# LN2's centred input from a product with a centred output projection, with new orders, loads, rings and table sets

## The chip, the cores and the metric

The kernel runs on the 8 cores of one Trainium2 chip. Each core computes 8 of the 64 sequences, in two groups of four, and no core talks to another. A time is the device time in microseconds (us) of one execution, that of the slowest core.

## The reference

Two layers follow each other on x (64 sequences of 64 positions, 256 channels). The first is a cross attention with an MLP, the second a recurrent block (an RWKV-like time mix and a channel mix). With the arguments left out:

```python
# layer 0: latents = x, context = ctx; 16 heads of 16; keys are context and x together
q  = latents @ q_w;  kv = concat([ctx, latents]) @ kv_w
a  = softmax(where(mask, q k / 16, -inf)) v
y  = rmsnorm(a @ out_w + latents)
x  = gelu(y @ mlp_w1) @ mlp_w2 + b2 + latents
# layer 1: 32 heads of 8
xa = ln1(x);  sx = shifted(xa) - xa
xm = xa + sx * (maa + tanh((xa + sx * maa_x) @ maa_w1) @ maa_w2)      # five mixes
r, k, v, g = xm @ Wr, xm @ Wk, xm @ Wv, silu(xm @ Wg);  w = exp(-exp(td + tanh(xm @ td_w1) @ td_w2))
s  = a_t + w_t * s;  out_t = r_t (u * a_t + s),  a_t = k_t v_t        # a scan over 64 positions
og = groupnorm(out) * g
x1 = x + og @ Wo.T
xc = ln2(x1);  sx2 = shifted(xc) - xc
out = x1 + sigmoid((xc + sx2 * fr) @ Wfr.T) * (relu((xc + sx2 * fk) @ Wfk.T) ** 2 @ Wfv.T)
```

A layer norm subtracts the mean over the 256 channels and scales by the root of the variance. Channels lie on the partitions here (two halves of 128), so a sum over channels is a matrix product.

## The kernel before, in words

A group is a tile of 256 columns (four sequences of 64 positions) in two halves of 128 channels. The two groups, 0 and 1, run staggered: while one is in attention, the other is in its MLP or its scans. Five engines run lists of named pieces, `0:ex3` being piece ex3 of group 0. The lists (`PE_ORDER`, `ACT_ORDER`, `DVE_ORDER`, `POOL_ORDER`, `SP_ORDER`) are written out by hand and each engine executes its list strictly in order, waiting on semaphores that other engines raise. `BANKS` says in which of the eight PSUM banks each product lies. `WARM` puts products of a matrix of ones (L451) ahead of a piece, whose results nobody reads.

Pieces that matter below. Attention: q, k0, k1, v0, v1 (projections, L441, L466, L473), sc0 and sc1 (scores, L507, with the mask added at L511, four banks each), mx (row maxima, DVE L946), ex (exponentials, ACT L743), pn (normalising, POOL L1137), tr (transposes), va (values), at (L961), o, and y, rms, lna, yn for the RMS norm (DVE L972, L981). MLP: w0 to w3 and c0 to c3 (L560), x1. LN1: hm0, mean0, ct0, sq0, hv0, var0, lnr0, nm0. Time mix: maa, xp, x4, tm (DVE), xm (POOL L1147), V, K, R, G, td1, td2. Scans: eight per group, with vb (values to banks), f (initial states, ACT L842), kv (L1071), st (the scan, DVE L1078), rs (POOL L1166, reads rr and st), ga (sum over heads). Then sum, cen, gsq, gvar, lng, gn and og: the group norm, in two column halves 1 and 2.

LN2 works on halves too. O1 multiplies og by Wo; res1 adds x1 (DVE L1110) and gives x2; hm1 adds the two channel halves of x2 (L995); mean1 multiplies that sum by a matrix of 1/256 (L446); ct1 subtracts the mean (L1003); then sq1, hv1, var1, lnr1, nm1 (L1020), sx1, xk1 and xr1, the products fk1, fr1 and fv1, relu1, sg1 and fin1, and store1. row0 and row1 (ACT L793, L799) put the first column of the shifted input in place after a small transfer `st_sb`.

At the start SP alone issues every transfer, in the order of `SP_ORDER`: h of group 0, weights q, s0 twice, weights k, vec, mats, mask (one row spread over 128 partitions), weights v, h of group 1, and the rest. `fold0` to `fold3` (DVE L920 to L941) scale weights once.

## Time and profile before

| what | value |
|---|---|
| three runs | 167.52, 167.61, 168.78 us |
| median | 167.61 us |
| profiled execution, its own time | 168.94 us |
| its span on the slowest core (core 1) | 167.1 us |
| spans of the eight cores | 161.8, 167.1, 162.1, 166.4, 166.2, 161.5, 162.2, 164.4 us |
| PE busy on core 1 | 147.6 us (88%), of which 13.1 us on products of ones |
| DVE, ACT, POOL busy on core 1 | 98.2, 97.2, 51.0 us |

The span runs from the first to the last instruction of a core. The profile's rows are of core 1 unless they say otherwise. PE's busy time is near the span, but an average hides that PE, DVE, ACT and POOL take turns in setting the pace. The mean granted clock differs from core to core.

### The profile page before, as it was taken

How to read it: one execution, taken by the hardware profiler on the slowest of the kernel's cores; microseconds unless marked ns; L12 is line 12 of the kernel's file. 1: busy time of each engine (PE TensorE's matmuls, PEld its weight loads, DVE VectorE, ACT ScalarE, POOL GpSimd, SP SyncE). 2: the span in 40 equal slices, each digit the busy share in tenths (PEclk: the TensorE clock that was granted, in tenths of full speed). 3: DMA queues.
4: the chain of work that ended last, by engine and by line, in shares of the span. 5: the costliest groups of instructions: out<-in, count | busy, mean ns of one | idle time of the engine just before them, and what ended most of it. 6: DMA issues, size and time to landing. Idle time of an engine off the chain costs nothing.

```text
span 167.1 us, 2914 instructions; the slowest of 8 cores (161.5 to 167.1 us)
## 1 busy us (share of the span) xinstructions
PE 147.6 (88%) x1040; PEld 106.4 (64%) x1040; DVE 98.2 (59%) x213; ACT 97.2 (58%) x295; POOL 51.0 (31%) x52
## 2 busy tenths in 40 slices
PE   7986998989989999899999988769995949999691
PEld 2634666878868888588787663437452417698490
DVE  0100549437585222633056299999898996797833
ACT  3070499979969953559122895107314905589680
POOL 1000072812704400000044409579859550000000
PEclk9997799999999999999999999999999995699999
DMA  5989999400000000000000000000000000001102
GB/s 142 194 117 316 338 345 287 165 4 1 1 6 0 0 4 2 0 0 0 4 0 0 0 0 4 0 0 0 4 0 2 0 2 0 0 6 31 31 0 63
DMA packets 5006, 8.65 MB, mean 52 GB/s; under 512 B 1344, under 2 KB 3584, under 8 KB 4864
## 3 DMA queue, kind: packets, MB, share of 16 engines
q1 hardware_dynamic: 4992, 8.47, 17.9%
q8 instruction: 8, 0.13, 0.4%
q14 instruction: 6, 0.05, 0.1%
HBM read 7.94 MB, written 0.52 MB: 51 GB/s over the span
## 4 chain that ended last, share of the span: by engine, by line
PE 50%; DVE 14%; ACT 14%; POOL 7%; issue 6%; DMA 5%; SPq 2%; DVEq 0%; ACTq 0%; POOLq 0%
PE psum L441 18%; PE psum L560 9%; DMA w_sb<-W 5%; ACT probs L743 5%; PE psum L473 4%; PE psum L521 3%; POOL rs L1166 3%; PE psum L507 3%; POOL xm L1147 3%; DVE st L1078 3%; PE psum L446 2%; ACT L710 2%; PE psum L533 2%; DVE psum L1071 2%; POOL z L1153 2%
## 5 line engine op out<-in xcount | busy, mean ns | idle before, releaser
L1137 POOL TENSOR_TENSOR probs<-probs,rsum 128x512 f32<-128x512 f32 x16 | 16.6, 1042 | 39.4 <-DVE rsum L951 39.4
L743 ACT ACTIVATE probs<-psum,neg_max 128x128 f32<-128x128 f32 x64 | 23.0, 444 | 3.7 <-DVE neg_max L946 3.7
L1166 POOL TENSOR_TENSOR rs<-st,rr 128x512 f32<-128x512 f32 x16 | 20.1, 1272 | 11.9 <-ACT rr L704 7.0
L1147 POOL TENSOR_TENSOR xm<-tmp,xs 128x512 f32<-128x512 f32 x10 | 11.6, 1181 | 31.7 <-DVE tmp L1059 29.5
L1078 DVE TENSOR_TENSOR_SCAN st<-decay,psum 128x512 f32<-128x512 f32 x16 | 19.0, 1207 | 0.2
L743 ACT ACTIVATION_READ_ACCUMULATOR probs<-psum,neg_max 128x1 f32 x64 | 17.7, 285 | 0.0
L441 PE MATMUL psum<-xm,w_sb 128*128 128x256 f32 x64 | 15.3, 387 | 1.1 <-POOL xm L1147 1.0
L946 DVE TENSOR_REDUCE neg_max<-psum 128x4 f32<-128x512 f32 x16 | 10.2, 679 | 8.7 <-PE psum L511 8.7
L441 PE MATMUL psum<-y,w_sb 128*128 128x256 f32 x64 | 14.8, 382 | 0.5 <-DVE y L981 0.4
L560 PE MATMUL psum<-hid,w_sb 128*128 128x256 f32 x64 | 15.2, 385 | 0.1
L441 PEld LDWEIGHTS psum<-xm,w_sb 128*128 128x128 f32 x64 | 11.7, 190 | 5.4 <-POOL xm L1147 2.9
L710 ACT ACT_TABLE_LOAD x11 | 14.1, 1283 | 0.2
L451 PE MATMUL psum<-ones_bf 128*128 128x512 bf16 x44 | 13.1, 441 | 1.0 <-POOL ones_bf L1127 1.0
L441 PEld LDWEIGHTS psum<-y,w_sb 128*128 128x128 f32 x64 | 11.9, 190 | 2.7 <-issue 0.7
L560 PEld LDWEIGHTS psum<-hid,w_sb 128*128 128x128 f32 x64 | 11.8, 190 | 2.5 <-issue 1.0
L1071 DVE TENSOR_TENSOR psum<-psum,kk 128x504 f32<-128x504 f32 x16 | 10.3, 681 | 2.4 <-ACT psum L842 1.2
L1059 DVE SCALAR_TENSOR_TENSOR tmp<-psum,vec,sx 128x256 f32<-128x256 f32 x16 | 6.8, 475 | 6.5 <-PE psum L591 5.7
L446 PE MATMUL psum<-hsum,mats 128*128 128x128 f32 (+1 forms) x24 | 6.9, 377 | 4.0 <-DVE hsum L995 3.1
L473 PE MATMUL psum<-w_sb,h_sb 128*128 128x256 f32 x32 | 8.4, 409 | 2.0 <-DMA w_sb<-W 2.0
L451 PEld LDWEIGHTS psum<-ones_bf 128*128 128x128 bf16 x44 | 4.7, 111 | 7.3 <-issue 3.5
L521 PE MATMUL psum<-mats,probs 128*128 128x128 f32 x64 | 8.8, 276 | 0.2
L776 ACT ACTIVATE hid<-psum,vec 128x256 f32<-128x256 f32 x16 | 6.6, 472 | 3.8 <-PE psum L560 3.8
(129 smaller groups left out, 267.4 us busy)
## 6 DMA issues: line engine op xcount, KB each, us to landing
w_sb<-W SPq DMA_DIRECT2D x1, 1504.0 KB, 16.8
w_sb<-W SPq DMA_DIRECT2D x1, 1280.0 KB, 10.6
h_sb<-hT SPq DMA_DIRECT2D x2, 512.0 KB, 6.3
w_sb<-W SPq DMA_DIRECT2D x1, 1024.0 KB, 13.9
w_sb<-W SPq DMA_DIRECT2D x3, 256.0 KB, 5.2
w_sb<-W SPq DMA_DIRECT2D x1, 768.0 KB, 12.5
maa_sb<-MAA SPq DMA_DIRECT2D x1, 512.0 KB, 9.7
out<-x SPq DMA_DIRECT2D x4, 128.0 KB, 2.1
```

What stands on the lines that cost most here:

```text
L441: last = mm(to[:, n * width:(n + 1) * width], w(name, k, m * P, m * P + P), rhs[k], start=(k == 0), stop=(k == 1))
L451: mm(to, ones_bf[:, :], ones_bf[:, :].unsqueeze(1).broadcast_to([P, 4, P]), start=True, stop=True)
L473: last = mm(to[:, i * C:(i + 1) * C], h_sb[:, g, k, 2 * n + i, :], w("v", k), start=(k == 0), stop=(k == 1))
L521: last = nc.tensor.transpose(to[:, n * P:(n + 1) * P], probs[:, u % PROBS, n, :], mat("ident"))
L560: last = mm(to[:, m * T:(m + 1) * T], w2_sb[:, 2 * n + i, m * P:(m + 1) * P], hid[:, n % 2, i, :], start=(n == 0 and i == 0 and m == 0), s ...
L710: sc.preload_act_table_set(table)
L743: last = fn(probs[:, u % PROBS, n, :], bank(g, f"s{u}")[:, n * P:(n + 1) * P], ACT.Exp, bias=neg_max[:, u % PROBS, n:n + 1], accum_out=sum ...
L1071: tt(states(g, n)[:, :, 1:S], states(g, n)[:, :, 1:S], batches(flat(kk[g]))[:, :, 0:S - 1], ALU.mult).then_inc(kv_made.sem, 1)
L1078: nc.vector.tensor_tensor_scan(st[:, n % STATES, :], decay[g][:, :, :, :].rearrange("p h b s -> p (h b s)"), bank(g, f"b{n}"), 0.0, ALU.mu ...
L1137: tt(probs[:, u % PROBS, :, :], probs[:, u % PROBS, :, :], rsum[:, u % PROBS, :].unsqueeze(2).broadcast_to([P, 4, KEYS]), ALU.mult).then_i ...
L1147: tt(xm[:, k % XM, :, :].rearrange("p h (b s) -> p (h b) s", b=GB), tmp[:, k % TMP, :, :].rearrange("p h (b s) -> p (h b) s", b=GB), xs[0] ...
L1166: tt(rs[:, (RH * g + n) % RS, :], st[:, n % STATES, :], flat(rr[g]), ALU.mult).then_inc(rs_made.sem, 1)
```

## The change

- **Start.** ACT issues weights q and k itself, ahead of its first table load. SP issues h, then a mask of both groups to 4 partitions only (after POOL has filled the tile with zeros), vec, mats, one s0, weights v, st_sb for row1, h of group 1, W2, and the other weights. On PE the scores sc0 come ahead of v1 and v0. On ACT row1 of group 0 comes ahead of ex0.
- **LN2.** `fold4` makes Wo with its mean over the output channels taken out (`wo_c`). New pieces C1 and C2 multiply og by it; ct1 and ct2 add the centred x1 that LN1 made (`x1_c`, now kept for both groups). hm1, hm2, mean1 and mean2 are gone. O1 and O2 stay, for the final sum alone, so res1 and res2 may come late.
- **Rings.** rs has 6 buffers for 5, xm has 5 for 3.
- **Table sets.** A third set holds exp and tanh together; each function lists the sets that may serve it. ACT has 12 table loads in its program before and 12 after, at other places.
- **Orders, banks, WARM.** All lists are new. Products of ones fall from 44 to 30: 17 ahead of q as before, then 7 ahead of maa of group 1, 5 ahead of C1 of group 0 and 1 ahead of cen1 of group 1.

PE at the very start, before:

```order
L451 MATMUL psum<-ones_bf 128x512 x17
L441 MATMUL psum<-h_sb,w_sb 128x256 x4
L466 MATMUL psum<-h_sb,w_sb 128x512 x4
L473 MATMUL psum<-w_sb,h_sb 128x256 x4
L507 MATMUL psum<-kt,qt 128x128 x16
L511 MATMUL psum<-mask_b,ones_bf 128x4x64 x4
L466 MATMUL psum<-h_sb,w_sb 128x512 x2
L473 MATMUL psum<-w_sb,h_sb 128x256 x4
```

And now:

```order
L455 MATMUL psum<-ones_bf 128x512 x17
L445 MATMUL psum<-h_sb,w_sb 128x256 x4
L470 MATMUL psum<-h_sb,w_sb 128x512 x4
L511 MATMUL psum<-kt,qt 128x128 x16
L515 MATMUL psum<-mask_b,ones_bf 128x4x64 x4
L477 MATMUL psum<-w_sb,h_sb 128x256 x8
L511 MATMUL psum<-kt,qt 128x128 x16
```

The scores (L507, now L511) moved ahead of the products with the v weights (L473, now L477).

DVE in the attention of group 0, around the first `at` piece (L961, now L985), before:

```order
L916 TENSOR_SCALAR mask_b<-mask_i 128x256
L951 RECIPROCAL rsum<-sums 128x4
L961 SCALAR_TENSOR_TENSOR attn<-psum,vec,o_even 128x256
L956 COPY probs_t<-psum 128x512
L946 TENSOR_REDUCE neg_max<-psum 128x4
L956 COPY probs_t<-psum 128x512
L946 TENSOR_REDUCE neg_max<-psum 128x4
L951 RECIPROCAL rsum<-sums 128x4
L946 TENSOR_REDUCE neg_max<-psum 128x4 x2
```

And now, from the last transposes copied ahead of that piece:

```order
L980 COPY probs_t<-psum 128x512 x2
L949 TENSOR_SCALAR w_sb<-w_sb 128x256 x4
L951 TENSOR_TENSOR same<-mats 128x128
L956 TENSOR_REDUCE wo_mean<-w_sb 128x2
L958 TENSOR_SCALAR wo_mean<-wo_mean 128x2
L961 TENSOR_SCALAR wo_c<-w_sb,wo_mean 128x256 x2
L985 SCALAR_TENSOR_TENSOR attn<-psum,vec,o_even 128x256
L970 TENSOR_REDUCE neg_max<-psum 128x4
L985 SCALAR_TENSOR_TENSOR attn<-psum,vec,o_even 128x256
L970 TENSOR_REDUCE neg_max<-psum 128x4 x2
```

The scaling of weights (L949), `same` and the four rows of fold4 (L956 to L961) now stand ahead of both `attn` rows and the first maxima of group 1. Before, the scaling stood behind y.

PE around LN2 of group 0, before (L441 with og is O1, O2; L446 mean and var; L652 is ga):

```order
L672 MATMUL psum<-og,same 128x256
L652 MATMUL psum<-rs,heads 32x512 x4
L441 MATMUL psum<-og,w_sb 128x128 x4
L451 MATMUL psum<-ones_bf 128x512 x8
L446 MATMUL psum<-hsum,mats 128x128
L652 MATMUL psum<-rs,heads 32x512 x4
L441 MATMUL psum<-og,w_sb 128x128 x4
L446 MATMUL psum<-hsum,mats 128x128 x2
```

And now (L684 is C2, then C1):

```order
L676 MATMUL psum<-og,same 128x256 x2
L656 MATMUL psum<-rs,heads 32x512 x4
L662 MATMUL psum<-z,bonus_w 128x256 x2
L445 MATMUL psum<-og,w_sb 128x128 x8
L684 MATMUL psum<-og,wo_c 128x128 x4
L455 MATMUL psum<-ones_bf 128x512 x5
L684 MATMUL psum<-og,wo_c 128x128 x4
L656 MATMUL psum<-rs,heads 32x512 x4
L450 MATMUL psum<-hsum,mats 128x128 x2
```

Two means are gone, four blocks of products with og stand where two stood, and five products of ones for eight.

```diff
-PROBS, RS, XM, TMP, STATES = 4, 5, 3, 2, 4
+PROBS, RS, XM, TMP, STATES = 4, 6, 5, 2, 4
...
-LEARNT, SQUASHED = "natural_log_exp_and_others", "gelu_apprx_tanh_and_others"
-TABLES = {"ex": LEARNT, "lna": LEARNT, "lnr": LEARNT, "lng": LEARNT, "e": LEARNT, "decay": LEARNT,
-          "ge": SQUASHED, "th": SQUASHED, "tw": SQUASHED, "G": SQUASHED, "sg": SQUASHED}
+ROOTS, SQUASHED, MIXED = "natural_log_exp_and_others", "gelu_apprx_tanh_and_others", "exp_and_others"
+TABLES = {"ex": (ROOTS, MIXED), "lna": (ROOTS,), "lnr": (ROOTS,), "lng": (ROOTS,), "e": (MIXED, ROOTS), "decay": (MIXED, ROOTS),
+          "ge": (SQUASHED,), "th": (MIXED, SQUASHED), "tw": (MIXED, SQUASHED), "G": (MIXED, SQUASHED), "sg": (SQUASHED, MIXED)}
...
-SP_ORDER = """0:h 0:loadq 0:s0 1:s0 0:loadk 0:loadc 0:mask 0:loadv 1:h 0:loadm 0:loado 0:loadf 1:mask 0:loadw 0:row0 0:loadr 0:row1 1:row0 1:row1 0:store1 0:store2
-WARM = {(0, "q"): 17, (0, "mean0"): 2, (0, "vb1"): 2, (0, "coef"): 5, (1, "maa"): 2, (0, "mean1"): 8, (0, "var2"): 2, (1, "var2"): 6}
+POOL_ORDER = """0:pn0 0:pn1 0:pn2 0:pn3 0:pn4 0:pn5 0:pn6 0:pn7 1:pn0 1:pn1 1:pn2 1:pn3 1:pn4 1:pn5 1:pn6 1:pn7 0:xm0 0:xm1 0:xm2 0:xm3 0:xm4 0:rk 0:rs0 0:rs1 0:rs2
+SP_ORDER = """0:h 0:mask 0:loadx 0:loadc 1:s0 0:loadv 0:row1 1:h 0:loadw 0:loadr 0:loado 0:row0 0:loadm 0:loadf 0:s0 1:row1 1:row0 0:store1 0:store2 1:store1
+WARM = {(0, "q"): 17, (1, "maa"): 7, (0, "C1"): 5, (1, "cen1"): 1}
...
         h_sb = sb("h_sb", [P, GROUPS, HALVES, GB, KEYS])
-        mask_i = sb("mask_i", [P, GB, S], i32)
-        mask_b = sb("mask_b", [P, GB, S], bf16)
+        mask_i = sb("mask_i", [P, GROUPS, GB, S], i32)
...
         s0_sb = sb("s0_sb", [P, GROUPS, RH, HALVES, GB])
-        xc = [sb(f"xc{n}", [P, HALVES, T]) for n in range(2)]
+        x1_c = sb("x1_c", [P, GROUPS, HALVES, T])
+        xn = sb("xn", [P, HALVES, T])
+        x2_c = sb("x2_c", [P, HALVES, T])
...
-                    wait(sp, mask_made, g, 0)
-                    sp.dma_start(mask_i[:, :, :].rearrange("p b s -> p (b s)"), maskT[g, :].partition_broadcast(P)).then_inc(mask_in.sem, 16)
+                    sp.wait_ge(blank.sem, 1)
+                    sp.dma_start(mask_i[0:P:P // PAIRS, :, :, :].rearrange("p g b s -> p (g b s)"),
+                                 maskT[:, :].rearrange("g t -> (g t)").partition_broadcast(PAIRS)).then_inc(mask_in.sem, 16)
...
-                    wait(pe, mask_made, g, 1)
+                    pe.wait_ge(mask_made.sem, 1)
...
                     last.then_inc(filled_by(g, "c") if n == 3 else mixed.sem, 1)
-                elif piece in ("mean0", "mean1", "mean2"):
-                    n = int(piece[-1])
+                elif piece == "mean0":
...
                     mm(bank_rows(g, piece), same8[:, :], rows_of(gsq, i), start=True, stop=True).then_inc(filled_by(g, piece), 1)
+                elif piece in ("C1", "C2"):
+                    i = int(piece[-1])
+                    wait(pe, og_made[i], g, 1)
+                    pe.wait_ge(folded.sem, FOLDS + 4)
+                    to = opened(g, piece)
+                    for m in range(HALVES):
+                        for k in range(HALVES):
+                            last = mm(to[:, m * TH:(m + 1) * TH], wo_c[:, k, m * P:(m + 1) * P], og[:, k, COLS[i]], start=(k == 0), stop=(k == 1))
+                    last.then_inc(filled_by(g, piece), 1)
...
             fn = nc.scalar.activation
-            loaded = [LEARNT]
-            sc.preload_act_table_set(LEARNT)
+            loaded = [ROOTS]
+            load_weights(sc, 0)
...
             def piece_of(g, piece):
-                table = TABLES.get(piece.rstrip("0123456789"))
-                if table and table != loaded[0]:
-                    loaded[0] = table
-                    sc.preload_act_table_set(table)
+                sets = TABLES.get(piece.rstrip("0123456789"))
+                if sets and loaded[0] not in sets:
...
                         wait(sc, fin_made[i], g, 0)
-                    taken(sc, g, f"mean{i}")
-                    fn(rows_of(sq[n], i), rows_of(xc[n], i), ACT.Square).then_inc(sq_made[i].sem, 1)
+                    taken(sc, g, ("mean0", "C1", "C2")[i])
+                    fn(rows_of(sq[n], i), x1_c[:, g, :, :] if i == 0 else rows_of(x2_c, i), ACT.Square).then_inc(sq_made[i].sem, 1)
...
                 if piece == "mask":
-
-                    ready(ve, g - 1, "s7")
-                    wait(ve, mask_in, g, 16)
-                    ts(mask_b[:, :, :], mask_i[:, :, :], 0, NEG, ALU.is_equal, ALU.mult).then_inc(mask_made.sem, 1)
+                    ve.wait_ge(blank.sem, 1)
+                    ve.wait_ge(mask_in.sem, 16)
+                    ts(mask_b[:, :, :, :], mask_i[:, :, :, :], 0, NEG, ALU.is_equal, ALU.mult).then_inc(mask_made.sem, 1)
...
                     ve.wait_ge(folded.sem, FOLDS)
+                elif piece == "fold4":
+                    ve.wait_ge(folded.sem, FOLDS)
+                    lo, hi = W_COLS["Wo"]
+                    nc.vector.tensor_reduce(wo_mean[:, :], w_sb[:, :, lo:hi], AX.X, ALU.add).then_inc(folded.sem, 1)
+                    ve.wait_ge(folded.sem, FOLDS + 1)
+                    ts(wo_mean[:, :], wo_mean[:, :], 1.0 / C, None, ALU.mult).then_inc(folded.sem, 1)
+                    ve.wait_ge(folded.sem, FOLDS + 2)
+                    for k in range(HALVES):
+                        ts(wo_c[:, k, :], w("Wo", k), wo_mean[:, k:k + 1], None, ALU.subtract).then_inc(folded.sem, 1)
...
                     last.then_inc(freed_by(g, "c"), 1)
-                elif piece in ("hm0", "hm1", "hm2"):
+                elif piece == "hm0":
+                    ready(ve, g - 1, "var0")
+
+                    taken(ve, g, "c")
+                    tt(hsum[0][:, :], x1[:, g, 0, :], x1[:, g, 1, :], ALU.add).then_inc(hm_made[0].sem, 1)
+                elif piece == "ct0":
+                    ready(ve, g, "mean0")
+                    tt(x1_c[:, g, :, :], x1[:, g, :, :], both(bank(g, "mean0")[:, 0:T]), ALU.subtract).then_inc(freed_by(g, "mean0"), 1)
+                elif piece in ("ct1", "ct2"):
+                    i = int(piece[-1])
+                    wait(ve, xs_made[i], g, 0)
+                    ready(ve, g - 1, f"fv{i}")
+                    ready(ve, g, f"C{i}")
+                    tt(rows_of(x2_c, i), bank_rows(g, f"C{i}"), x1_c[:, g, :, COLS[i]], ALU.add).then_inc(freed_by(g, f"C{i}"), 1)
+                elif piece in ("hv0", "hv1", "hv2"):
                     i = int(piece[-1])
                     n = min(i, 1)
-                    ready(ve, g - 1, f"var{i}")
-
-                    taken(ve, g, ("c", "O1", "O2")[i])
-                    src = (x1, x2)[n]
-                    tt(hsum[n][:, COLS[i]], src[:, g, 0, COLS[i]], src[:, g, 1, COLS[i]], ALU.add).then_inc(hm_made[i].sem, 1)
-                elif piece in ("ct0", "ct1", "ct2"):
-                    i = int(piece[-1])
-                    n = min(i, 1)
-                    wait(ve, xs_made[i], g, 0)
-                    if n == 1:
-                        ready(ve, g - 1, f"fv{i}")
-                    ready(ve, g, f"mean{i}")
-                    tt(rows_of(xc[n], i), (x1, x2)[n][:, g, :, COLS[i]], both(bank(g, f"mean{i}")[:, 0:COLS[i].stop - COLS[i].start]),
-                       ALU.subtract).then_inc(freed_by(g, f"mean{i}"), 1)
-                elif piece in ("hv0", "hv1", "hv2"):
-                    i = int(piece[-1])
-                    n = min(i, 1)
-                    ready(ve, g, f"mean{i}")
+                    if i == 0:
+                        ready(ve, g, "mean0")
+                    else:
+                        ready(ve, g - 1, f"var{i}")
                     wait(ve, sq_made[i], g, 1)
                     tt(hsum[n][:, COLS[i]], sq[n][:, 0, COLS[i]], sq[n][:, 1, COLS[i]], ALU.add).then_inc(hv_made[i].sem, 1)
                 elif piece == "nm0":
+                    wait(ve, xs_made[0], g, 0)
                     wait(ve, rstd_made[0], g, 1)
-                    tt(xc[0][:, :, :], xc[0][:, :, :], both(r_rs[0][:, :]), ALU.mult).then_inc(scaled[0].sem, 1)
...
 
+                    taken(ve, g, f"O{i}")
                     taken(ve, g, f"fv{i}")
                     tt(x2[:, g, :, COLS[i]], x2[:, g, :, COLS[i]], rows_of(ft, i), ALU.add).then_inc(fin_made[i].sem, 1)
...
             po.memset(ones_bf[:, :], 1.0).then_inc(fills.sem, 1)
+            po.memset(mask_i[:, :, :, :], 0).then_inc(blank.sem, 1)
```

## Rows read from the trace of the kernel before

**Rows 1.** Spans and mean granted TensorE clock of three cores.
```profile
core 1: 167.1 us, clock 0.969
core 2: 162.1 us, clock 1.000
...
core 5: 161.5 us, clock 1.000
```

**Rows 2.** Timeline, core 1, start (start us, us, engine line operation, [idle before <- releaser]).
```profile
6.54 1.91 PE L441 MATMUL psum<-h_sb,w_sb 128*128 128x256 f32 x8
...
11.97 0.69 ACT L730 ACTIVATE kt<-psum,vec 128x512 f32<-128x512 f32 x1 [0.90 <-PE psum L466]
...
13.91 2.72 PE L473 MATMUL psum<-w_sb,h_sb 128*128 128x256 f32 x8 [2.03 <-DMA w_sb<-W]
...
18.75 2.48 DVE L946 TENSOR_REDUCE neg_max<-psum 128x4 f32<-128x512 f32 x4 [6.08 <-PE psum L511]
```

**Rows 3.** The same stretch on core 5.
```profile
12.25 0.69 ACT L730 ACTIVATE kt<-psum,vec 128x512 f32<-128x512 f32 x1 [0.82 <-PE psum L466]
...
13.81 1.17 PE L507 MATMUL psum<-kt,qt 32*128 32x128 f32 x32
...
15.11 2.48 DVE L946 TENSOR_REDUCE neg_max<-psum 128x4 f32<-128x512 f32 x4 [4.54 <-PE psum L511]
```

**Rows 4.** The first projection on core 2.
```profile
7.50 1.89 PE L441 MATMUL psum<-h_sb,w_sb 128*128 128x256 f32 x8
```

**Rows 5.** Page and list of DMA issues, core 1 (KB each, us to landing).
```profile
GB/s 142 194 117 316 338 345 287 165 4 1 1 6 0 0 4 2 0 0 0 4 0 0 0 0 4 0 0 0 4 0 2 0 2 0 0 6 31 31 0 63
...
w_sb<-W SPq DMA_DIRECT2D x1, 1504.0 KB, 16.8
...
st_sb<-stT SPq DMA_DIRECT2D x4, 4.0 KB, 7.8
```

**Rows 6.** Timeline, PE, core 1, end of attention.
```profile
49.51 5.42 PE L441 MATMUL psum<-y,w_sb 128*128 128x256 f32 x24 [0.43 <-DVE y L981]
```

**Rows 7.** Timeline, ACT and DVE, core 1, the same stretch.
```profile
37.74 0.37 ACT L743 ACTIVATE probs<-psum,neg_max 128x128 f32<-128x128 f32 x1 [1.08 <-DVE neg_max L946]
...
46.45 0.89 DVE L934 TENSOR_SCALAR w_sb<-w_sb 128x256 f32<-128x256 f32 x4
```

**Rows 8.** Timeline, core 1, MLP to first scans: PE, ACT, POOL.
```profile
70.81 1.99 PE L441 MATMUL psum<-y,w_sb 128*128 128x256 f32 x8
...
91.88 1.28 ACT L710 ACT_TABLE_LOAD   x1
...
91.31 2.31 POOL L1147 TENSOR_TENSOR xm<-tmp,xs 128x512 f32<-128x512 f32 x2 [2.17 <-PE psum L441]
```

**Rows 9.** Timeline, DVE, core 1, scans of group 1 and what follows.
```profile
118.40 1.28 DVE L1071 TENSOR_TENSOR psum<-psum,kk 128x504 f32<-128x504 f32 x2 [0.73 <-ACT psum L842]
...
132.48 2.32 DVE L1078 TENSOR_TENSOR_SCAN st<-decay,psum 128x512 f32<-128x512 f32 x2
...
140.64 0.42 DVE L1090 TENSOR_TENSOR gt<-psum,gt 128x256 f32<-128x256 f32 x1
```

**Rows 10.** Timeline, PE, core 1, LN2 of group 0.
```profile
131.43 1.16 PE L441 MATMUL psum<-og,w_sb 128*128 128x128 f32 x8
132.43 1.89 PE L451 MATMUL psum<-ones_bf 128*128 128x512 bf16 x8
136.45 0.49 PE L446 MATMUL psum<-hsum,mats 128*128 128x128 f32 x2 [2.13 <-DVE hsum L995]
```

**Rows 11.** Timeline, core 1, the end: ACT, DVE.
```profile
148.98 0.49 ACT L799 ACTIVATE xs<-st_sb,minus_b 128x4 f32<-128x4 f32 x2 [0.29 <-DVE sx L1034]
...
164.14 0.42 DVE L1119 TENSOR_TENSOR x<-x,sq 128x256 f32<-128x256 f32 x1
```

**Rows 12.** The end of core 5, DVE.
```profile
158.51 0.42 DVE L1119 TENSOR_TENSOR x<-x,sq 128x256 f32<-128x256 f32 x1
```

**Rows 13.** Windows, core 1, the clock (PEclk: share of full speed).
```profile
140.00:145.00 5.00, 4.59 (x14) 0.53 0.00 0
```

83 lines of the change are left out of this document (45 added, 38 removed), and 22 rows, old and new, of the table BANKS.

## The prediction, made before the changed kernel was run

> **What bounds the kernel now.** I read the spans of the cores first. The time is that of the slowest core, and the cores differ: core 1 needs 167.1 us at a mean granted clock of 0.969, core 5 needs 161.5 at 1.000 [rows 1]. Next come the two timelines of the start. On core 1 the product with the v weights starts at 13.91 after PE had waited 2.03 us for that transfer, and the first row maximum starts at 18.75 [rows 2]. On core 5 nothing is waited for there and the maximum starts at 15.11 [rows 3]. The last operation of DVE starts at 164.14 on core 1 [rows 11] and at 158.51 on core 5 [rows 12]: 5.63 us apart, of which 18.75 - 15.11 = 3.64 us stand there since the start. The other 2.0 us arise late, where core 1 has a stretch at a granted clock of 0.53, close to the lower level of 1.2 GHz [rows 13].
>
> The timelines of the engines then show three regimes. From the scores to about 95 us PE is nearly always busy, with single waits such as 0.43 us for y [rows 6]. From there to the last scan at 132.48 DVE, with kv and st, and POOL, with xm and rs, set the pace [rows 9]. In the rest, short operations of DVE, PE and ACT wait for each other: mean1 of group 0 finds PE idle for 2.13 us behind eight products of ones [rows 10].
>
> **The change, part by part.** I take the new lists and lay the durations and distances of core 1's rows along them. At seven places I compare the start of the same operation. The difference is the lead.
>
> 1. *Start.* The scores need only q, k and the mask. kt1 ends at 11.97 + 0.69 = 12.7 [rows 2]. From the start of the scores to the first maximum it is 15.11 - 13.81 = 1.3 us at full clock [rows 3], so the maximum comes at 14.0 for 18.75: lead **4.75**. The v products move into the time in which ACT works on exponentials. A core like core 5 gains less: scores at 12.94 + 0.1 for 13.81, about 0.8 us. row1 now stands on ACT ahead of ex0, so the whole softmax is queued behind a small transfer. It is seventh on SP, issued near 3.9 us behind the v weights; such transfers took 7.8 us in the middle [rows 5], which gives 11.7, ahead of 12.7. Its cover is 1 us. row0 stands behind ex6 of group 0, near 27 us. About 6 MB are issued ahead of it; the sums of the GB/s row (slices of 4.18 us) give 6.07 MB at 25.1 us, with the slow slices of 117 and 194 in them [rows 5]. I take nothing for it. The mask's wait for POOL's zeros is under 0.5 us, and the mask lies behind h anyway.
>
> 2. *End of attention.* DVE now has the weight scaling (0.89 [rows 7]), `same`, the reduction (512 elements, as a maximum: 2.48 / 4 = 0.62 [rows 2]), one small scaling and two of 256 columns (a quarter of 0.89 each) ahead of at0, the first maxima of group 1 and at1: some 2.1 us. DVE has 2.5 us in hand ahead of the maxima, and I find them 0.65 us late. at1 is then just in time for o, behind bias2. w starts at 43.9 for 49.51 [rows 6]: lead **5.6**, but one block of transposes and the first va of group 1 (1.5 us of PE) are still owed, which leaves 4.1.
>
> 3. *To the scans of group 1.* c2 and c3 of group 0 and group 1 now cover the wait for the RMS norm ahead of 70.81 [rows 8], and four products of ones are gone: 1.9. xm3 no longer waits for the product V to free a buffer, 2.17 on POOL [rows 8]. On ACT the copy of K and four states stand ahead of a table load that stood ahead of them (1.28 [rows 8]), worth 0.3. kv0 of group 1 starts at 109.9 for 118.40 [rows 9]: lead **8.5**.
>
> 4. *Last scan.* DVE does the same eight kv and eight scans, and now both halves of og (four operations of 0.3 to 0.4) where one stood: the last st ends at 126.9 for 132.48 + 2.32 = 134.8 [rows 9]: lead **7.9**.
>
> 5. *sum1 of group 1.* Between that scan and 140.64 [rows 9] there were res1, two hm, og2, ct1, two large ones and res2, with waits on PE. Now there are ct2, ct1, gate, hv1, bonus, hv2 and two res: 3.4 us for 5.8. Start 130.3: lead **10.3**. The four blocks C of both groups cost PE about 1.0 each (1.16 for such a block [rows 10]), the four means saved 0.5 each. Those of group 0 lie beside scans that DVE must finish anyway; 5 products of ones stand where 8 stood.
>
> 6. *row1 of group 1.* og1 of group 1 now has C1 behind it instead of O, res, hm and mean, and it isn't held for og2. row1, which needs sx2 of group 0, starts at 135.4 for 148.98 [rows 11]: lead **13.6**, of which the 2.0 us of the slow clock are a part.
>
> 7. *End.* Two table loads, two half norms and the feed-forward follow as before, less one mean each: the last operation ends at 149.9 for 164.56 [rows 11]: lead **14.6**.
>
> So core 1 at full clock would take 167.1 - 14.6 = 152.5. Three things are put back. The first projection starts at 7.50 on core 2 and at 6.54 on core 1 [rows 2, 4], and the slowest core will be one that starts late: 1.0. A late stretch at the lower clock will probably hit some core again, as PE has as many gaps in the scans as before and fewer products of ones to fill them: 2.0. For waits too short to be laid along the lists I take 0.5. That is a span of **156.0**. Against the profiled execution's own 168.94 (1.8 above its span) it means 157.8; the median of the runs, 167.61, stands 0.5 above the span of 167.1, so I predict **156.5**, 11 us or 6.6% less.
>
> The products C, the wo_c tile, the larger rings and exp with tanh in one set are not in the trace. C is bounded by nothing (hidden) and 4 x 1.16 = 4.6 us (all on the path); I take 1, the two of group 1, as they are nearest to O in the tail. Table loads are 12 and 12, and I take a loaded set's own cost as equal, 1.28; if exp and tanh from the new set ran slower or quicker, the about 60 us between would show nothing below 0.5 either way.
>
> **A rule that speaks against the start.** h, q and k are 1 MB together. At the rates of the first two slices, 142 and 194 GB/s, the 256 KB of k take 1.3 us [rows 5]. If ACT's transfers of q and k take turns with h on the same engines, h is complete only with k, and q starts up to 1.3 us later. The Trainium skill (DMA: Bandwidth & Descriptors, Queues, rings and completion order) says that each DMA engine goes round between the queues that have work, a packet at a time. By that rule k's bytes would stand ahead of h's last ones; no row here shows it, since SP alone issues in the kernel before.
>
> **The rivals.** (a) *h late*: the mechanism just told, with 1.3 us at the start that PE never makes up: 157.8. For it: both queues are full at once. Against it: k moved alongside in any case, and PE is with ones until 6.5. (b) *Last weights late*: the fold on DVE waits for the feed-forward weights, now last. Before, the loads go on into the eighth slice, which ends at 33.4 us, with 165 GB/s in it [rows 5]; the fold comes near 32.4 here, so three us more pass one for one into o: 159.5. Against it: less mask traffic. (c) *Only the start counts*: the leads of 3, 5 and 6 are lost in waits of the new order, and core 1's 4.75 stay: 163. (d) *Nothing*: the v wait was contention of neighbouring cores and only moves to k or the mask; the late cores stay 3.6 us behind, and the rest cancels: 167. (e) *Slower*: row1's transfer lands late and the softmax stands behind it. Each us beyond 12.7 costs one. From 156.5 it takes 12.8 us, a landing at 25.5, to be slower by 1%; then the time is above 169.3, say 170. The longest landing in the list is 16.8 us for 1.5 MB [rows 5], which from 3.9 gives 20.7 and 164.5, so this needs the small transfer to be overtaken by the loads issued behind it.
>
> **How the numbers follow.** My case has 0.57, (a) 0.11, (b) 0.14, (c) 0.11, (d) 0.04, (e) 0.03. The time is that of the first, 156.5. The range goes down by the clock stretch and half a us of C to 153.8, and up to 162.5, which takes in (a), (b) and most of what lies between (b) and (c). About 1% is what can be told from no change, and it divides the chances: faster 0.93, same 0.04, slower 0.03.
>
> **What would show it.** Right: no wait of PE for v, first maxima at 14 to 15 us on every core, and spans of the cores within 3 us of each other; w of group 0 near 44, kv0 of group 1 near 110, row1 near 136 plus what the start is late. Wrong: ACT idle ahead of ex0 for st_sb (e); DVE idle ahead of the scaling L949 (b); leads that shrink from place 3 on (c); a granted clock near 0.5 inside the PE-bound stretch up to 95 us, where PE loses half of it one for one, would break the sum.

## The result, and the profile after

The changed kernel takes **161.85 us** (median of 4 runs, 161.62 to 162.41) beside 167.69 for the kernel before (4 runs, 167.52 to 168.78). The ratio is 0.964, 95% interval 0.959 to 0.969: 3.6% less. The forecast was 156.5; 161.85 lies in its range of 153.8 to 162.5, but of the 11.1 us that the point forecast took off, 5.8 came. In some executions of several kernels the cores of one die or both show a mean clock of 0.81 to 0.87 and the time is 13 to 21 us longer; a kernel that had many such executions is read below by its other cores, stretch by stretch, and not by its median. All rows of this section are of the profiled execution of 162.41 us, with a span of 160.6.

The spans of the changed kernel, with the mean granted clock:

```profile
core 0: 158.8 us, clock 1.000
core 1: 160.6 us, clock 0.989
core 2: 159.8 us, clock 0.989
...
core 5: 159.8 us, clock 0.985
```

Before, core 1 stood 5.6 us above core 5 [rows 1]; now 1.8 us separate the slowest core from the fastest. Core 1 has lost 6.5 us, core 5 only 1.7.

The start, core 1, PE and DVE (start, duration, engine, line, operation; in brackets the idle time ahead and what ended it):

```profile
7.71 1.99 PE L445 MATMUL psum<-h_sb,w_sb 128*128 128x256 f32 x8 [0.80 <-DMA w_sb<-W]
...
14.18 1.17 PE L511 MATMUL psum<-kt,qt 32*128 32x128 f32 x32 [1.04 <-ACT kt L745]
...
15.39 3.72 PE L477 MATMUL psum<-w_sb,h_sb 128*128 128x256 f32 x16
```

```profile
15.45 1.89 DVE L970 TENSOR_REDUCE neg_max<-psum 128x4 f32<-128x512 f32 x3 [5.04 <-PE psum L515]
```

The wait for the v weights [rows 2] is gone: the v products start at 15.39 without one. The first maximum starts at 15.45 for 18.75.

The end of attention on core 1 (PE), and its granted clock in windows (us, PE busy with number of matmuls, PEclk as a share of full speed, DMA share, GB/s):

```profile
33.18 1.97 PE L477 MATMUL psum<-w_sb,h_sb 128*128 128x256 f32 x8
35.08 1.08 PE L537 MATMUL psum<-probs_t,vv 128*32 128x128 f32 x32
36.09 1.17 PE L511 MATMUL psum<-kt,qt 32*128 32x128 f32 x32
37.08 0.29 PE L515 MATMUL psum<-mask_b,ones_bf 1*128 1x256 bf16 x4
37.30 1.95 PE L497 MATMUL psum<-vec,w_sb 128*128 128x1 f32 x16
39.21 3.62 PE L445 MATMUL psum<-attn,w_sb 128*128 128x256 f32 x8
```

```profile
35.00:40.00 5.00, 5.00 (x87) 0.94 0.00 0
40.00:45.00 5.00, 5.00 (x51) 0.72 0.02 5
```

The eight matmuls of the product o take 3.62 us here and 1.97 on core 0, which keeps the full clock throughout; from 39.60 to 42.60 the granted clock was 0.50, the lower level of 1.2 GHz. Ahead of it PE was busy without a gap, though from 35.08 to 39.21 with narrow work: 32 columns of output for va, 32 rows for the scores, one column for bias2. Six of the eight cores had it (o took 2.52 to 3.62 us), cores 0 and 3 had not. The stretch at 0.53 that the kernel before had between 140 and 145 [rows 13] is not there any more. The row of clocks by slices shows the one dip:

```profile
PEclk9999999999699999999999999999999999999999
```

From the scans of group 1 to the end, core 1:

```profile
116.38 2.46 DVE L1096 TENSOR_TENSOR psum<-psum,kk 128x504 f32<-128x504 f32 x4 [0.74 <-ACT psum L857]
...
130.83 2.32 DVE L1103 TENSOR_TENSOR_SCAN st<-decay,psum 128x512 f32<-128x512 f32 x2
133.07 0.40 DVE L1025 TENSOR_TENSOR x_c<-psum,x_c 128x256 f32<-128x256 f32 x1
...
157.64 0.42 DVE L1145 TENSOR_TENSOR x<-x,sq 128x256 f32<-128x256 f32 x1
```

```profile
142.62 0.47 ACT L814 ACTIVATE xs<-st_sb,minus_b 128x4 f32<-128x4 f32 x2
143.11 1.28 ACT L725 ACT_TABLE_LOAD   x1
...
151.16 1.28 ACT L725 ACT_TABLE_LOAD   x1
```

These answer to [rows 9, 11]: kv0 of group 1 at 116.38 for 118.40, the last scan ends at 133.15 for 134.8, row1 at 142.62 for 148.98, the last operation starts at 157.64 for 164.14.

**Where the 6.5 us of core 1 come from**, by the same six stretches in both traces. Core 0 shows what remains where the clock is full and the loads come in time in both.

| stretch | core 1 before | after | core 0 before | after |
|---|---|---|---|---|
| start to first projection | 6.54 | 7.71 | 6.93 | 7.01 |
| to the first maximum | 12.21 | 7.74 | 8.54 | 7.63 |
| to w of group 0 | 30.76 | 32.09 | 30.77 | 31.04 |
| to kv0 of group 1 | 68.89 | 68.84 | 68.89 | 68.84 |
| to the end of the last scan | 16.40 | 16.77 | 16.41 | 16.78 |
| to the last end on DVE | 29.76 | 24.91 | 27.75 | 24.91 |

Two stretches gain, 4.47 and 4.85 us on core 1: from the first projection to the first maximum, and the tail behind the last scan. The other four lose 2.8 together. The 85 us between the first product w and the last scan, which the prediction had giving 2.3 us, give nothing on either core.

### The profile page after: what moved, and what is told of

It reads as the page before. It is cut to its first block, busy times and chain, and to the rows that moved or that the text cites. A ratio compares the mean times of both kernels' runs of the same rounds, so it can differ in the third digit from the quotient of the medians.

```text
span 160.6 us, 2942 instructions; the slowest of 8 cores (158.8 to 160.6 us)
## 1 busy us (share of the span) xinstructions
PE 144.0 (90%) x1050; PEld 105.9 (66%) x1050; DVE 97.9 (61%) x212; ACT 97.0 (60%) x295; POOL 51.9 (32%) x53
## 4 chain that ended last, share of the span: by engine, by line
PE 54%; DVE 20%; ACT 10%; issue 7%; DMA 4%; POOL 2%; DVEq 0%; ACTq 0%; POOLq 0%
PE psum L445 20%; PE psum L564 7%; DVE st L1103 5%; PE psum L470 4%; DMA w_sb<-W 4%; PE psum L477 3%; PE psum L525 3%; PE psum L511 3%; DVE psum L1096 3%; PE psum L647 2%; PE psum L537 2%; ACT probs L758 2%; DVE hid L919 2%; ACT L725 1%; PE psum L595 1%
## 5 line engine op out<-in xcount | busy, mean ns | idle before, releaser
L758 ACT ACTIVATION_READ_ACCUMULATOR probs<-psum,neg_max 128x1 f32 x64 | 15.9, 249 | 0.0
L725 ACT ACT_TABLE_LOAD x11 | 14.1, 1283 | 0.2
L970 DVE TENSOR_REDUCE neg_max<-psum 128x4 f32<-128x512 f32 x16 | 10.3, 678 | 5.6 <-PE psum L515 5.6
L455 PE MATMUL psum<-ones_bf 128*128 128x512 bf16 x30 | 9.2, 460 | 2.9 <-DVE st L1103 1.9
L525 PE MATMUL psum<-mats,probs 128*128 128x128 f32 x64 | 9.4, 277 | 0.2 <-POOL probs L1164 0.2
L525 PEld LDWEIGHTS psum<-mats,probs 128*128 128x128 f32 x64 | 7.7, 145 | 2.9 <-issue 2.1
L975 DVE RECIPROCAL rsum<-sums 128x4 f32<-128x4 f32 x16 | 2.5, 172 | 10.5 <-ACT probs L758 10.5
L445 PE MATMUL psum<-hid,w_sb 128*128 128x128 f32 x64 | 8.1, 280 | 0.9 <-DVE hid L919 0.7
## 6 DMA issues: line engine op xcount, KB each, us to landing
w_sb<-W SPq DMA_DIRECT2D x1, 1504.0 KB, 14.6
```

The lines of the kernel that those rows point to most:

```text
L445: last = mm(to[:, n * width:(n + 1) * width], w(name, k, m * P, m * P + P), rhs[k], start=(k == 0), stop=(k == 1))
L455: mm(to, ones_bf[:, :], ones_bf[:, :].unsqueeze(1).broadcast_to([P, 4, P]), start=True, stop=True)
L525: last = nc.tensor.transpose(to[:, n * P:(n + 1) * P], probs[:, u % PROBS, n, :], mat("ident"))
L725: sc.preload_act_table_set(sets[0])
L758: last = fn(probs[:, u % PROBS, n, :], bank(g, f"s{u}")[:, n * P:(n + 1) * P], ACT.Exp, bias=neg_max[:, u % PROBS, n:n + 1], accum_out=sum ...
L970: nc.vector.tensor_reduce(neg_max[:, u % PROBS, :], bank(g, f"s{u}").rearrange("p (n k) -> p n k", n=4), AX.X, ALU.max, negate=True).then_ ...
```

## The experiments

Twelve kernels ran. Four came first, variants of the changed kernel.

### The clock at o: ones ahead of bias2

```diff
-WARM = {(0, "q"): 17, (1, "maa"): 7, ...
+WARM = {(0, "q"): 17, (0, "bias2"): 4, (1, "maa"): 7, ...
```

> The changed kernel with four products of ones put ahead of bias2 of group 0, which stands between sc0 of group 1 and o of group 0. In the changed kernel the granted clock is 0.72 over 40 to 45 us on core 1, and o takes 3.62 us there for 1.97 in the kernel before; core 0, at full clock, starts w1 at 45.68 for 47.54. Theory 1 (the sparse stretch of va1, sc0 and bias2 lets the clock fall): the ones keep it at full, o takes 1.97, the cores' spans lose 1.0 to 1.8 us less the 0.9 that the ones cost: 160.8 to 161.3 for 161.85. Rival (the clock falls for a reason in the products' history that ones don't mend, or another stretch takes the fall over): o still 3.6 on most cores, 161.9 to 162.7.

The execution read here took 161.91 us, with spans of 158.0 to 160.1. On core 1, PE:

```profile
35.56 1.04 PE L455 MATMUL psum<-ones_bf 128*128 128x512 bf16 x4
36.43 1.84 PE L497 MATMUL psum<-vec,w_sb 128*128 128x1 f32 x16
38.13 1.97 PE L445 MATMUL psum<-attn,w_sb 128*128 128x256 f32 x8
```

o takes 1.97 us on all eight cores. From the first maximum to w it is 31.15 us on core 1, against 32.09 with the lower clock and 31.04 at the full one. So four products of ones buy some of the stretch back on a core that would have dipped and cost 0.1 to a core that would not. The forecast of 160.8 to 161.3 missed all the same, for on cores 2 and 4, the slowest with 160.1, another stretch ran at a lower clock (core 2, window, PE, clock), and kv0 of group 1 came 1.0 us later behind it:

```profile
110.00:115.00 5.00, 5.00 (x29) 0.80 0.00 0
```

That the ones prevent the dip at o is likely but not shown. For it: with the same order and no ones, o was lengthened on six of eight cores in the changed kernel and on four of eight with the smaller rings. Against it: the kernel with the means (below) has the same PE order ahead of o, no ones, and o at 1.97 on all eight cores; so has the kernel before, with bias2 right ahead of o too, but a wide v0 between its scores and va1.

### The third table set

```diff
-TABLES = {"ex": (ROOTS, MIXED), ... "e": (MIXED, ROOTS), "decay": (MIXED, ROOTS), ... "G": (MIXED, SQUASHED), ...
+TABLES = {"ex": (ROOTS,), ... "e": (ROOTS,), "decay": (ROOTS,), ... "G": (SQUASHED,), ...
```

> The changed kernel with the two table sets of before in place of three. With the changed lists the exponentials and tanh of the time mix of both groups then need loads of 1.28 us between them: about 3 or 4 more. Theory 1: ACT has idle time of 1 to 4 us behind most of them in the time mix, so only the load ahead of decay of group 1 and that ahead of gate's tanh reach the chain: 162.5 to 163.5. Rival (the sets carry a good part of the 5.8 us): 164 to 166.

On cores 0, 1, 4 and 5, which kept the clock, the spans are 161.2 to 161.8; over all six executions such cores need 160.6 to 162.2, where those of the changed kernel need 158.7 to 160.6. The page counts 13 table loads for 11, where three or four more had been expected. Core 1 reaches kv0 of group 1 at 114.92, and needs 18.79 us from there to the end of the last scan instead of 16.77. ACT and DVE on core 1:

```profile
122.97 1.28 ACT L725 ACT_TABLE_LOAD   x1
124.26 0.60 ACT L866 ACTIVATE gt<-psum 128x512 f32<-128x512 f32 x1
124.76 0.38 ACT L872 ACTIVATE og<-psum 128x256 f32<-128x256 f32 x1
125.16 1.28 ACT L725 ACT_TABLE_LOAD   x1
```

```profile
117.95 3.44 DVE L1103 TENSOR_TENSOR_SCAN st<-decay,psum 128x512 f32<-128x512 f32 x3 [0.57 <-ACT decay L846]
...
127.48 0.42 DVE L1127 TENSOR_TENSOR og<-gate,og 128x256 f32<-128x256 f32 x1 [0.76 <-ACT og L715]
```

The copy of G (gt) stands between two loads and DVE waits, for decay and for the scale of og. The third set is worth **2.0 us** in the order of the changed kernel, about what the first theory had. The Trainium skill (ScalarE: Activation LUTs, What ACT_TABLE_LOAD costs) gives 1283 ns for the load and about 1380 ns of drain on top. The rows agree with the first figure; the next operation starts 0.01 us behind each load, so of the second they show nothing.

### Larger rings

```diff
-PROBS, RS, XM, TMP, STATES = 4, 6, 5, 2, 4
+PROBS, RS, XM, TMP, STATES = 4, 5, 3, 2, 4
```

> The changed kernel with the rings of before: rs 5 buffers for 6, xm 3 for 5. Theory 1: POOL's xm3 of group 0 waits 2.6 us for DVE's tmp in the changed kernel, not for a buffer, and V and td1 are read long before, so the rings matter little: 161.7 to 162.3. Rival (the 2.17 us that my sum gave to xm's ring are real): 163.5 to 164.3.

The edit takes the rings back to their old size: 162.04 us in the execution read here, spans 158.7 to 160.2, and from w to kv0 of group 1 the same 68.84 us on core 0. Its POOL on core 0, and that of the changed kernel on core 0 under it:

```profile
89.47 2.42 POOL L1174 TENSOR_TENSOR xm<-tmp,xs 128x512 f32<-128x512 f32 x2 [2.69 <-DVE tmp L1084]
```

```profile
89.49 2.49 POOL L1174 TENSOR_TENSOR xm<-tmp,xs 128x512 f32<-128x512 f32 x2 [2.62 <-DVE tmp L1084]
```

The wait of 2.17 us for a free buffer [rows 8] has been replaced by one as long for tmp: in the new order DVE does the residual of group 1, its sum of halves and its centring between the tmp of xm2 and xm3. The larger rings are worth nothing, as the first theory had it.

### Who issues the loads of q and k

```diff
-            load_weights(sc, 0)
-            load_weights(sc, 4)
...
+                    if g == 0:
+                        load_weights(sp, 0)
+                        load_weights(sp, 4)
```

> The changed kernel with weights q and k issued by SP behind h, as second and third transfers, and no transfer issued by ACT. Theory 1 (h, q and k share the engines; in the changed kernel the first projection waits to 7.71 on core 1 and vec lands at 9.66, late): q would start at 6.5 to 7.3, but vec, mats and v move back by two issues (1.2 us); first maximum at 14.5 to 15.5 on all cores and 161.3 to 162.3. Rival (ACT's queue saves the time of issue): first maximum 1 us later, 162.5 to 163.3.

In the profiled execution only cores 2 and 3 kept the clock, at 159.1 and 159.4. On core 2 the first projection starts at 6.51 and the maximum at 14.15, as in the changed kernel (6.62 and 14.69). Over its executions the cores that kept the clock need 158.7 to 160.0. No difference is to be seen.

### One part alone on the kernel before: scores, and loading

```diff
-PE_ORDER = """0:q 0:k0 0:k1 0:v1 0:sc0 1:k1 ...
+PE_ORDER = """0:q 0:k0 0:k1 0:sc0 0:v1 1:k1 ...
-ACT_ORDER = """0:qt 0:kt0 0:kt1 0:vv1 0:ex0 ...
+ACT_ORDER = """0:qt 0:kt0 0:kt1 0:ex0 0:vv1 ...
```

> The kernel before with one edit in its lists: sc0 of group 0 ahead of v1 on PE, and ex0 ahead of the copy of v1 on ACT. Theory 1 (the wait for the v weights on four cores is worth what the start shows): the first maximum comes near 14.3 to 15 us on all cores for 18.75 and 15.11, and about 3 us stay to the end on the late cores: 164.0 to 165.5 for 167.7. Rival (the v wait only moves behind the scores, where v1 must still be done for the next blocks, and the mask lands at 12.4 on those cores): 166.5 to 167.7.

166.32 us (165.49 to 167.82, 10 runs), ratio 0.990, interval 0.986 to 0.995. The late cores are gone: spans of 162.1 to 163.7, first maxima at 14.4 to 15.4. But the gain is below both 164.0 to 165.5, which the first theory had, and the 3.6 us of the late cores: from the first maximum to w it takes 31.5 to 33.2 us for 30.8, where the product v1 now stands too.

The loading list, the mask once for both groups and q and k on ACT's queue, alone:

```diff
-SP_ORDER = """0:h 0:loadq 0:s0 1:s0 0:loadk 0:loadc 0:mask 0:loadv 1:h ...
+SP_ORDER = """0:h 0:mask 0:loadx 0:loadc 1:s0 0:loadv 0:row1 1:h 0:loadw ...
...
+            load_weights(sc, 0)
+            load_weights(sc, 4)
```

> The kernel before with the loads of the changed one alone: q and k weights issued by ACT, one small mask for both groups on 4 partitions, SP's new order. The lists of PE and ACT stay, so v1 stands ahead of the scores. Theory 1 (the mask spread over 128 partitions from one row is what makes v late on four cores): v lands near 10 to 11 us everywhere, no core waits for it, spans fall to those of the unhindered cores, 162 to 163, plus what h comes later: 163 to 164.5. Rival (v is late by neighbouring cores' loads in any order): 166.5 to 168.

168.84 us (167.27 to 171.01), ratio 1.000, interval 0.994 to 1.006, where the first theory had 163.0 to 164.5. In the profiled execution no core waits for v; first maxima at 14.9 to 16.2, spans 162.9 to 163.8 and one of 166.2. So each of the two parts takes the wait of 2 us away by itself, and core 1 falls from 167.1 to 162.8 and 162.9; with the loading alone the median still did not move. Its clock did: 0.964 to 0.988 on all cores, with stretches below full speed at the start (0.81 to 0.84 from 15 to 30 us on core 1) and from 120 us on, where the scores' kernel has 0.981 to 1.000. That this is the reason is only argued.

### The means back in the changed kernel

res, hm and mean for LN2 instead of the products C, no fold4, each piece near its partner in the changed lists:

```diff
-PE:  0:O2 0:O1 0:C2 0:C1 1:ga1 ...  0:fr1 1:C1 0:fv1 0:fk2 0:fr2 1:C2 0:fv2 1:var1 1:O2 1:O1 1:var2
+PE:  0:O2 0:O1 0:mean2 0:mean1 1:ga1 ...  0:fr1 1:O1 0:fv1 0:fk2 0:fr2 1:mean1 1:O2 1:mean2 0:fv2 1:var1 1:var2
-DVE: 1:st7 0:ct2 0:ct1 1:gate ...
+DVE: 1:st7 0:res2 0:hm2 0:res1 0:hm1 0:ct2 0:ct1 1:gate ...
```

> The changed kernel with LN2's input made as before: res, hm and mean instead of C, no fold4, the pieces put at the places of C and ct in the lists. Theory 1 (C takes res, hm, a mean product and three hand-overs out of each half's chain, 1.0 to 1.5 us for each group's chain that reaches the end, and loses 2 us of PE): 163.0 to 164.5 for 161.85. Rival (the new lists carry it all, and C costs as much PE as it saves): 161.5 to 162.2.

174.51 us, ratio 1.037 (1.029 to 1.045): slower than before. Both theories missed it. Up to the last scan it is the changed kernel (131.35 on core 1), then it needs 36 us instead of 25. PE and DVE, core 1:

```profile
133.16 0.80 PE L450 MATMUL psum<-hsum,mats 128*128 128x128 f32 x2 [4.72 <-DVE hsum L1006]
...
147.27 2.05 PE L445 MATMUL psum<-og,w_sb 128*128 128x128 f32 x8 [3.49 <-ACT sx L894]
```

```profile
131.70 1.41 DVE L1006 TENSOR_TENSOR hsum<-x 128x128 f32<-128x128 f32 x1
```

PE stands for 4.7 and 3.5 us behind products that need a value from DVE's place far down its list, and its clock falls below full speed behind both waits. This does not price C: it prices means in an order laid out for C.

The start of this kernel is that of the changed one, and on one core, 6, it is late again: PE waits for the k weights, the product behind the wait takes 5.38 us for 3.60, and the first maximum comes at 18.87.

```profile
11.18 5.38 PE L470 MATMUL psum<-h_sb,w_sb 128*128 128x512 f32 x8 [2.97 <-DMA w_sb<-W]
```

### C alone on the kernel before, and with the scores

C1 and C2 take the places of mean1 and mean2, and 5 products of ones stand ahead of C1 for 8 ahead of mean1.

```diff
-PE:  0:O1 0:mean1 1:ga1 0:O2 0:var1 0:mean2 ...
+PE:  0:O1 0:C1 1:ga1 0:O2 0:var1 0:C2 ...
-DVE: 0:fold2 0:yn ... 0:res1 0:hm1 0:og2 0:ct1 ... 0:res2 0:hm2
+DVE: 0:fold2 0:fold4 0:yn ... 0:res1 0:og2 0:ct1 ... 0:res2
```

> The kernel before, in its own lists, with LN2's path alone exchanged: C1 and C2 from wo_c stand where mean1 and mean2 stood, hm1 and hm2 are gone, 5 products of ones stand ahead of C1 where 8 stood ahead of mean1. On cores that keep the full clock the stretch from the last scan to the last operation is 27.75 us before (core 0: 131.54 to 159.29) and 24.91 after (core 0: 131.30 to 156.21). Theory 'the path is what the tail gained': here that stretch takes 25 to 26 us, median 165.0 to 166.0. Rival 'the new order of the tail is what gained': 27 to 28 us and 167.6, within 0.5.

169.0 us (10 runs), ratio 1.006 (1.001 to 1.010). From the last scan to the end it takes 28.0 us on core 0 and 28.2 on core 1, for 27.75 before: nothing gained. The theory that the path is what the tail gained (25 to 26 us there) is refuted for the old places. Where I put fold4, ahead of yn, it costs 1.0 us (first maximum to w 31.8 for 30.8), which is the loss.

> The kernel before with two parts: C for the means, as in the run beside it, and the scores ahead of the v product. Theory 'these two are the whole gain': 161.5 to 163.0, as the start alone gave 166.3 and took the late cores away, and the tail gives 2 to 2.8 more; spans of the cores 158.5 to 160.5. Rival 'order, rings, table sets and loading bring a part of their own': 164 or more.

Ratio 0.983 (0.969 to 0.998), lowest run 165.3, spans 162.9 to 163.5, no core with a clock below 0.99; the theory had 161.5 to 163.0. The rest of the gain is not in these two parts. Core 2 of this kernel shows a long operation right behind the last scan, on DVE, with POOL beside it:

```profile
132.76 1.50 DVE L1126 TENSOR_TENSOR og<-gate,og 128x256 f32<-128x256 f32 x1
```

```profile
131.49 2.48 POOL L1190 TENSOR_TENSOR rs<-st,rr 128x512 f32<-128x512 f32 x2 [1.02 <-DVE st L1102]
```

### fold4 later, and o ahead of bias2

```diff
-DVE: 0:fold4 0:at0 1:mx0 0:at1 ... 1:y 1:ysum 1:yn 0:x1
+DVE: 0:at0 1:mx0 0:at1 ... 1:y 1:ysum 1:yn 0:fold4 0:x1
```

> The changed kernel with fold4 (reduction, scaling and two subtractions on DVE, 35.18 to 36.73 on core 0) moved from ahead of at0 to behind yn of group 1. Theory 'o waits for PE's own bias2, not for DVE': attn is ready earlier by up to 1.5 us, bias2 still ends at 38.4, o starts as before: 161.9, within 0.4. Rival 'at1 held o': o starts 0.5 to 1.3 us earlier and the time is 161 or less.

Ratio 0.967 (0.954 to 0.980), 163.57 to 164.0 in two executions and 161.95 in the fastest: not told apart from the changed kernel. o starts as before (23.67 us behind the first maximum on core 1, 23.76 in the changed kernel), w 0.45 us earlier, but from w to the first scan it takes 50.16 us instead of 49.20: fold4 now holds x1 of group 0, and PE waits for it (core 2):

```profile
68.68 0.70 PE L450 MATMUL psum<-hsum,mats 128*128 128x256 f32 x2 [0.70 <-DVE hsum L1016]
```

The next kernel has this move and two more:

```diff
-PE:  1:sc0 0:bias2 0:o 1:tr0
+PE:  1:sc0 0:o 0:bias2 1:tr0
-DVE: 1:in0 0:fold3 1:mx3 1:in1 0:y 1:pt0
+DVE: 1:in0 1:mx3 1:in1 0:y 0:fold3 1:pt0
```

> As the run beside it, and bias2 moved from ahead of o to behind it, fold3 behind y. o then starts when at1 is done, some 1.2 us earlier than 38.40 on core 0, and bias2's 16 products of one column fill PE's waits behind o (0.34 and 0.66). Theory 'the half clock at o came from bias2 and the scores standing ahead of it': o takes 1.97 us on all cores instead of 3.4 to 3.6 on cores 1, 2 and 5; together 159.5 to 160.5. Rival 'the clock falls for the sum of short products, wherever bias2 stands': a stretch near 0.5 follows behind bias2 in the transposes or in w, and the time is 161 to 162.

Ratio 0.967 (0.952 to 0.981), lowest 162.7, spans 159.5 to 160.9, where 159.5 to 160.5 had been expected as the time. o takes 1.97 us on all eight cores and starts 0.5 us earlier, held by at1:

```profile
38.22 1.97 PE L445 MATMUL psum<-attn,w_sb 128*128 128x256 f32 x8 [1.36 <-DVE attn L985]
```

but bias2 is then paid between o and w, which comes 0.5 us later than in the changed kernel on a full-clock core (31.5 for 31.04). Of the 1.95 us of bias2 some 1.4 had been hidden behind the wait for at1. Neither is a better kernel.

### The order of the tail on the kernel with the scores moved

This is the kernel before with the scores ahead of v1, and with these moves on DVE; on PE, O2 of group 1 goes behind mean1.

```diff
-... 0:gn2 0:og1 1:kv6 1:kv7 1:st6 1:st7 0:res1 0:hm1 0:og2 0:ct1
+... 0:gn2 0:og1 0:og2 1:kv6 1:kv7 1:st6 1:st7 0:res1 0:hm1 0:ct1
-... 1:gn1 0:xr1 1:gn2 0:xk1 1:og1 1:og2 0:nm2 0:sx2 0:xr2 0:xk2 1:res1 1:hm1
+... 1:gn1 0:xr1 0:xk1 1:og1 0:nm2 0:sx2 0:xr2 0:xk2 1:res1 1:hm1 1:gn2 1:og2
```

> The kernel before with the scores ahead of the v product (alone 166.32, ratio 0.9904) and, of the tail's order, only this: og2 of group 0 ahead of the last two scans, gn2 and og2 of group 1 behind xk2 of group 0, O2 of group 1 behind mean1 on PE. LN2 keeps its means. From the last scan to the first table load of the tail it was 12.65 us on core 0 before (131.54 to 144.19), 12.17 with C at the old places, 9.96 after (131.30 to 141.26). Theory 'the gain of the tail is DVE's order, C only makes it possible to go further': 10.5 to 11.3 here, the last scan up to 0.8 later, and a median of 164.4 to 165.4. Rival 'without C the means' waits keep the place': 12 us or more and 166.3, within 0.5.

176.33 us, ratio 1.043 (1.039 to 1.047), with spans of 172.2 to 174.5. DVE and ACT, core 1:

```profile
130.18 0.42 DVE L1102 TENSOR_TENSOR og<-gate,og 128x256 f32<-128x256 f32 x1 [2.49 <-ACT og L700]
```

```profile
125.94 1.28 ACT L710 ACT_TABLE_LOAD   x1
127.24 0.60 ACT L851 ACTIVATE gt<-psum 128x512 f32<-128x512 f32 x1
127.86 1.28 ACT L710 ACT_TABLE_LOAD   x1
129.15 0.48 ACT L698 ACTIVATE og<-psum,vec 128x256 f32<-128x256 f32 x1
```

In the list of the kernel before, G of group 1 stands on ACT between the two logarithms of og, so og2 waits for two table loads. Ahead of the last two scans it holds them: they end at 134.48 for 131.56 in the kernel with the scores alone. PE then idles for 5.50 us and its clock is 0.50 from 135 to 140; the tail takes 36 us. In the changed kernel there is one load, ahead of both logarithms, and both og are done before the last scans (core 0, ACT and DVE):

```profile
121.86 0.60 ACT L866 ACTIVATE gt<-psum 128x512 f32<-128x512 f32 x1
122.36 0.38 ACT L872 ACTIVATE og<-psum 128x256 f32<-128x256 f32 x1
122.75 1.28 ACT L725 ACT_TABLE_LOAD   x1
```

```profile
126.34 0.43 DVE L1130 TENSOR_TENSOR og<-og,attn 128x256 f32<-128x256 f32 x1
```

So the new place of og2 rests on the new place of G. Both theories on record for this run missed; neither of them had the place of G in it.

## Why the prediction was right and wrong

The leads on core 1 at the seven places were forecast as 4.75, 5.6, 8.5, 7.9, 10.3, 13.6 and 14.6 us. They are 3.30, 1.97, 2.02, 1.65, 3.7, 6.36 and 6.50.

- **Step 1, start**, lead 4.75: measured 3.30 on core 1. The mechanism held in the profiled execution: no wait for v on any core, first maxima at 14.5 to 15.5. Of the missing 1.45, 1.17 is the first projection at 7.71, for which 1.0 was put back at the end; the other 0.3 lies mostly between the end of kt on ACT (13.92) and the scores that wait for it (14.18), which the sum put at the same instant. It is not rival (a): over the eight cores the projection starts at 6.94 on average before and at 6.90 after. But PE now waits for the q weights on three cores, 0.22 to 0.80 us, and for the k weights on two others, 0.28 and 0.71, and 2.97 on one core of the kernel with the means. So the wait is not gone for good. That it only moves to k was rival (d); it holds on that one core. The Trainium skill (DMA: Bandwidth & Descriptors, Queues, rings and completion order) says that a DMA engine goes round between the queues that have work; these waits are all that the rows show of it, and they don't show that it is their cause. Row1 on ACT cost nothing, so (e) did not occur.
- **Step 2, end of attention**, a lead of 5.6: measured 1.97. 1.65 of it is the half clock at o. This place was named among the things that would break the sum, but priced at nothing; the late stretch that was put back with 2.0 did not come. The two nearly cancel. At full clock the stretch still grew by 0.27 where 0.85 was to be gained; fold4 ahead of at0 is 0.45 of this distance of 1.1 (31.04 with it, 30.6 with fold4 later and with the means). (b) was right in its place, DVE ahead of o, but neither in its size of 3 us nor in its cause: nothing waited for weights there.
- **Step 3, to the scans of group 1**, 2.9 us of additional lead: measured 0.05. **This is the step that failed.** Its largest term, 2.17 for the rings, is zero. The error was to take the idle time of one engine for time on the path: the idle time stayed and only its releaser changed. The other terms were 1.9 for waits and ones on PE and 0.3 on ACT, less 1.5 for one block of transposes and one va of group 1 that were still owed. The owed work came: 36 more matmuls between w and the first scan, four transposes and 32 of va. The 1.9 was too large. On core 1 before, PE was busy for 47.66 of the 48.43 us there, so all its waits were 0.77; after it is 49.05 of 49.20, on core 0 too. Of the four products of ones only two stood there. Up to the first scan the new order thus takes 0.77 more, and it returns 0.8 from there to kv0 of group 1, where DVE is busy for 18.15 of 19.64 us. This is not rival (c), which had the lead lost in waits of the new order.
- **Step 4, scans**, −0.6: measured −0.37. Right, but with a part not priced: the third table set is worth 2.0 us here, and the prediction gave ACT's table loads no more than the 0.3 of step 3. Without it this stretch is 18.79 us.
- **Steps 5 to 7, tail**, 6.7 with the clock: measured 4.85, of it 2.84 at the full clock (core 0: 27.75 to 24.91) for 4.7. Step by step 2.0 for 2.4, 2.7 for 3.3, 0.1 for 1.0. Up to the first table load of the tail core 0 goes from 12.65 (131.54 to 144.19) to 9.96 (131.30 to 141.26), 2.69 of the 2.84; from there on next to nothing is left. The last term, 1.0, was mis-sized: a mean less brought 0.1.
- **C** was taken as a cost of 1 us. That the path itself gives nothing in the old places is shown (28.0 us for 27.75); how much of the 2.69 needs it, and how much is order that would also go with the means, stays open: the two attempts to separate them lengthened the tail by 8 us and more.
- **The sum.** Against the forecast lead of 14.6 on core 1 the trace shows 6.5; 8.1 are missing, of which the 3.5 put back cover 2.8 in kind (late projection, a half-clock stretch) and 0.7 in excess. What remains is step 3 with 2.85, the tail with 1.85 and attention and start with 0.8, less 0.2 for the scans and 0.7 of excess: 4.6, the distance from 156.0 to 160.6. The times miss by 0.75 more, 5.35 (156.5 to 161.85): the prediction set the median only 0.5 above a span, but that span was of another, slower execution. In each of the four executions now the time is 1.8 above the slowest core's span.
- **Who was right.** The likeliest case by direction and mechanism at its two ends, rival (c) by number (163) and by where the leads stop growing, but not by its reason. That 161.85 lies in the range is in part luck: its upper end was set to take in (a) and (b), and neither happened. Had the core at full clock been laid out beside the slowest one, as in the table above, the 5.6 us between cores [rows 1, 12] and the change's own gain would not have been added up in one lead: at full clock and with the loads in time the change is worth 3.1 us (core 0, 159.29 to 156.21).
